# Delta rule: the spread keys stored component-outermost instead of component-innermost

**Profiler page.** One profiled execution on the slowest core, in us unless ns is written; L12 is line 12 of the kernel. 1 busy time (PEld: TensorE's weight loads), 2 busy tenths in 40 slices (PEclk: granted clock), 3 DMA queues, 4 the chain that ended last, 5 costly groups with the idle time before them and its releaser, 6 DMA issues. The chain is left out here.

```text
span 728.0 us, 9147 instructions
## 1 busy us (share of the span) xinstructions
PE 635.2 (87%) x3389; PEld 369.6 (51%) x3391; DVE 454.6 (62%) x823; ACT 276.9 (38%) x453; POOL 339.6 (47%) x285
## 2 busy tenths in 40 slices
PE   3649898999998899999686588889999788989997
PEld 2616444444434344444263455756777664858843
DVE  5672455677845557775378826789999433374790
ACT  2101255545553355556137147643443125430000
POOL 4400104798992088898400040029998002355880
PEclk8555799999999999999889778799999776699999
DMA  7000000000000000000000000000000023000000
GB/s 196 18 0 1 0 1 1 1 1 1 1 0 1 0 1 1 1 1 1 0 1 0 1 0 1 0 1 0 1 0 1 4 88 108 1 0 2 1 0 29
DMA packets 12514, 8.54 MB, mean 12 GB/s; under 512 B 4075, under 2 KB 11445, under 8 KB 12469
## 3 DMA queue, kind: packets, MB, share of 16 engines
q1 hardware_dynamic: 11045, 7.26, 3.6%
q10 hardware_dynamic: 1040, 0.52, 0.2%
q0 software_dynamic: 384, 0.17, 0.1%
HBM read 7.42 MB, written 0.52 MB: 11 GB/s over the span
## 5 line engine op out<-in xcount | busy, mean ns | idle before, releaser
L728 DVE TENSOR_REDUCE peaks<-bank 128x2 f32<-128x1024 f32 (+1 forms) x80 | 91.3, 1141 | 62.2 <-PE bank L859 49.7
L645 ACT ACTIVATE probs<-bank 128x1024 f32<-128x1024 f32 (+1 forms) x80 | 78.4, 1022 | 58.8 <-PE bank L899 48.8
L917 PE MATMUL bank<-probs,values 128*64 128x512 f32 (+1 forms) x320 | 78.8, 607 | 0.0
L574 POOL TENSOR_TENSOR prob_sums<-prob_sums,probs 128x1024 f32<-128x1024 f32 x32 | 75.7, 2365 | 6.5 <-ACT probs L645 5.1
L1474 POOL TENSOR_TENSOR dr_asked<-dr_state,queries 128x512 f32<-128x512 f32 x32 | 48.9, 1527 | 57.7 <-ACT dr_state L1580 57.4
L748 DVE RECIPROCAL sum_inverse<-squared 128x256 f32<-128x256 f32 x32 | 55.0, 1735 | 21.5 <-ACT squared L657 21.5
L571 POOL TENSOR_TENSOR prob_sums<-probs 128x1024 f32<-128x1024 f32 x16 | 38.0, 2376 | 58.9 <-ACT probs L645 58.9
L1580 ACT ACTIVATE dr_state<-bank 128x256 f32<-128x256 f32 x64 | 24.5, 383 | 48.9 <-DVE dr_padded L1697 40.6
L1861 PE MATMUL bank<-dr_xn,identity 128*128 128x256 f32 x128 | 42.2, 412 | 0.7 <-DVE dr_xn L1710 0.6
L1858 PE MATMUL bank<-dr_state,identity 128*128 128x256 f32 x128 | 39.7, 392 | 1.8 <-DVE queries L1680 1.0
L2162 POOL TENSOR_TENSOR routed_x_low<-scored_low,expert_mask 128x512 fp32r<-128x512 f32 x16 | 25.0, 1568 | 29.2 <-PE bank L2331 19.6
(11 more groups left out here) (407 smaller groups left out, 1338.7 us busy)
## 6 DMA issues: line engine op xcount, KB each, us to landing
x_wkv<-in_L_xattn_Wkv SPq DMA_DIRECT2D x2, 512.0 KB, 6.1
rt_raw<-in_L_ffn_rt_gate SPq DMA_DIRECT2D x1, 1024.0 KB, 6.0
rt_raw<-in_L_ffn_rt_up SPq DMA_DIRECT2D x1, 1024.0 KB, 8.6
x_rows<-in_x ACTq DMA_DIRECT2D x1, 512.0 KB, 4.0
x_wq<-in_L_xattn_Wq SPq DMA_DIRECT2D x1, 512.0 KB, 4.0
x_wo<-in_L_xattn_Wo SPq DMA_DIRECT2D x1, 512.0 KB, 8.1
ffn_w<-in_L_ffn_w SPq DMA_DIRECT2D x2, 256.0 KB, 5.4
out<-out_rows SPq DMA_DIRECT2D x2, 256.0 KB, 2.6
```

The source lines that it names most:

```text
L574: s.pool(nc.gpsimd.tensor_tensor(total, total, probs[:, side, kt, :, :], ALU.add))
L645: a(probs[0:w, n % 2, kt, :, :], bank[0:w, at:at + 2, :], ACT.Exp).then_inc(sem("probs_ready"), 1)
L728: v.tensor_reduce(target, source, AX.X, ALU.max).then_inc(sem("max_taken"), 1)
L917: ins = mm(bank[at, OUT, :], values[0:w, kt, j * P + hh * DH0:j * P + (hh + 1) * DH0], probs[0:w, n % 2, kt, hh, :], start=kt == 0, stop=k ...
```

**Old kernel.**

| what | value |
|---|---|
| time, median of 3 | 724.14 us |
| the profiled execution: its time, its span | 729.72 us, 728.0 us |
| granted TensorE clock, mean | 0.888 |
| busy: TensorE, VectorE, ScalarE, GpSimd | 635.2, 454.6, 276.9, 339.6 us |
| VectorE in the token loop, L1697, L1704, L1710 | 64 instructions each |

**Task.**

```python
def _delta_rule(q, k, v, beta):            # b, 16 heads, 512 tokens, 8 components
    q = q * dk ** (-0.5)
    S0 = jnp.zeros((b, h, dk, dv))
    def step(S, inp):
        q_t, k_t, v_t, b_t = inp
        v_new = (v_t - jnp.einsum('bhd,bhdm->bhm', k_t, S)) * b_t[..., None]
        S = S + jnp.einsum('bhd,bhm->bhdm', k_t, v_new)
        o_t = jnp.einsum('bhd,bhdm->bhm', q_t, S)
        return (S, o_t)
```

**Change tried.** The buffer of the spread keys is laid out as (component, chunk, token) instead of (chunk, token, component), as that of the queries is. The copies of both engines now write 32 contiguous tokens per chunk, where before they wrote elements 8 apart; the loop reads the 8 components of a token's key at a step of 32 x 32 = 1024 elements, where before they were side by side. The size of the buffer stays, and the scratch views of it are taken over the flat buffer as before.

```diff
--- before.py
+++ after.py
@@ -1392,7 +1392,7 @@
         lengths = sb("lengths", [P, 2, TILES, HEADS, 1])
         wide = sb("wide_lengths", [P, 2, TILES, HEADS, DH])
         values = sb("dr_values", [P, INST, CHUNK, 2])
-        keys8 = sb("keys8", [P, INST, CHUNK, DH])
+        keys8 = sb("keys8", [P, DH, INST, CHUNK])
         queries8 = sb("queries8", [P, DH, INST, CHUNK])
         S = sb("dr_state", [P, STEPS, INST, 2, DH])
 
@@ -1407,7 +1407,7 @@
         folded = sb("dr_folded", [P, STEPS, DH // 2, INST, 2])
         starts = sb("dr_starts", [P, INST, 1, DH])
 
-        keys_flat = keys8[:, :, :, :].rearrange("p i c d -> p (i c d)")
+        keys_flat = keys8[:, :, :, :].rearrange("p d i c -> p (d i c)")
 
         sums = s.bank[:, 4:8, :].rearrange("p k n -> p (k n)")
         tokens = sums.rearrange("p (s i k) -> p i s k", i=INST, k=2)
@@ -1544,7 +1544,7 @@
                     m = 16 * n + DH * b + d
                     act.wait_ge(sem("spread_done"), m + 1)
                     at = slice(b * CHUNKS, (b + 1) * CHUNKS)
-                    a(queries8[:, d, at, :] if n else keys8[:, at, :, d],
+                    a((queries8 if n else keys8)[:, d, at, :],
                       bank[:, m % 4, :].rearrange("p (c s) -> p c s", s=CHUNK), ACT.Copy
                       ).then_inc(sem(("keys_spread", "queries_spread")[n]), 1)
 
@@ -1669,7 +1669,7 @@
                     for d in range(1, DH, 2):
                         m = DH * b + d
                         dve.wait_ge(sem("spread_done"), m + 1)
-                        v.tensor_copy(keys8[:, b * CHUNKS:(b + 1) * CHUNKS, :, d],
+                        v.tensor_copy(keys8[:, d, b * CHUNKS:(b + 1) * CHUNKS, :],
                                       bank[:, m % 4, :].rearrange("p (c s) -> p c s", s=CHUNK)
                                       ).then_inc(sem("odd_keys_spread"), 1)
                     low_part(0, b, 2 + b + 1)
@@ -1687,7 +1687,8 @@
                 state_shape = [P, CHUNKS, 2, DH]
 
                 def key(token, b):
-                    return keys8[:, halves[b], token:token + 1, :].to_broadcast(state_shape)
+                    return (keys8[:, :, halves[b], token:token + 1].rearrange("p d i o -> p i o d")
+                            .to_broadcast(state_shape))
 
                 def read_state(token, b):
 
```

**Estimate beforehand.** The prediction took VectorE to bound the token loop. From 724.1 us it subtracted 3.3 us for the stores and added 27.5 us for the scattered reads: 748.3 us, given as 748 us, range 737 to 757 us.

**After the run.** Slower: a run takes 2.8% more time than it did.

The changed kernel takes 741.41 us (median of 4 executions, 739.41 to 747.01) against 723.49 us before: slower by a ratio of 1.0276, 95% interval 1.0216 to 1.0336, that is by 17.9 us. The profiled execution has a span of 745.3 us, against 728.0 us before.

The account below looks back on a forecast made before the run.

Parts of the forecast that it names:

- VectorE bounds the loop: Token loop: VectorE is busy 74.74 of 78 us and waits for almost nothing, so longer instructions move the end.
- What the contiguous stores give: Ahead of the loop: 8 VectorE key copies drop from 1148 to 688 ns, 3.7 us busy time, 3.3 us counted.
- What a scattered read costs: Token loop: 128 products read key components 4096 bytes apart, 0.17 to 0.23 us more each; 27.5 us taken.
- strided sum: Read witness: a sum over 128 elements 32 bytes apart, 373 ns against 287 side by side, 0.67 ns more per element.
- strided copy: Key copies ahead of the loop: 512 elements written 32 bytes apart, 1148 ns against 688 side by side, 0.90 ns per element.
- The other side: Token loop: the key operand's port fetches one element per cycle whatever the step; loop unchanged, 720.8 us; chance about one in five.

**Why the prediction was right, and what was mis-sized.**

**The main cause.** The change lets the token loop of the delta rule read the 8 components of a key 4096 bytes apart instead of side by side. Each of the 128 products that read a key grew from about 422 to about 608 ns, VectorE is the bound of that loop, and the loop grew from 78.3 to 99.4 us. The elements cost more because each lies alone in its piece of 16 bytes: read at a step of 8 bytes, where two share such a piece, the product took 418 ns, and at 16 bytes, where none do, 591 ns. With the new stores but the old side-by-side reads the kernel took 722.31 us (ratio 0.9961); with the old stores but the scattered reads it took 744.03 us (ratio 1.0270). The whole loss is the reads'.

**VectorE bounds the loop.** Right. The forecast held that it waits for almost nothing, so that longer instructions move the end. Its busy time grew by 21.2 us and the loop by 21.1 us; its waits for others stayed at 1.0 us before the products. TensorE's matmuls of the update had waited 0.6 us for VectorE's products and now waited 11.7 us, and GpSimd's product with the queries, which had waited twice for a kept state, now waited 22 times (57.4 us in all before, most of it ahead of the loop, 69.4 us after): they gained slack, as forecast.

**What the contiguous stores give.** The sign was right, the size only in part. Forecast were 3.3 us, of 3.7 us of busy time of VectorE. Its 8 key copies went from 1148 to 687 ns each, its busy time between the first of them and the loop fell by 3.8 us (14.23 to 10.45 us), and the loop started 2.9 us earlier in the changed kernel's profile, which looks like a hit. But TensorE's granted clock ahead of the loop was 0.90 in the kernel before and 1.00 there. With the new stores at a clock of 0.90 the same stretch took 16.55 us instead of 17.90: 1.3 us are gained, and the key copies wait 3.4 us for TensorE's spreads instead of 1.8. So at an equal clock some two thirds of the busy time that went turned into waits, where the forecast let 0.4 of 3.7 us do so. The kernel with the new stores and the old reads took 2.3 us less than the kernel before. The forecast also left out ScalarE's copies, which write the other half of the keys and fell from 1189 to 599 ns.

**What a scattered read costs.** The mechanism was right, and the size was this prediction's weak term: 27.5 us forecast, 21.1 us measured, which is 6.4 of the 6.9 us between 748.3 and 741.41 us. There are two reasons. The extra cost was 187 ns per product, 187 / 256 = 0.73 ns per element, between the 0.67 of the strided sum and the 0.90 of the strided copy; the forecast leaned towards the copy, a write, although the sum was the only read. And 128 x 187 ns = 23.9 us of longer durations became only 21.1 us, because consecutive instructions of VectorE overlap at their ends, and the longer ones overlap more: the durations of its 192 instructions add up to 83.2 us before and 107.1 us after, and the overlaps in them to 8.1 and 10.7 us. Each product cost the loop 165 ns. With the strided sum's 0.67 ns the term would have been 128 x 256 x 0.67 ns = 22 us and the time 742.8 us; that nearness would have been part luck, as the lower price would have stood in for the overlap that the sum leaves out.

**The other side.** The rival held that the second operand's port fetches one element per cycle whatever the step, and ended at 720.8 us. It was refuted by the products themselves: 425 ns side by side, 606 ns at the step where nothing but the read was changed, with the same key operand and the same first operand in PSUM.

**What it was not.** Not the power of two: with a step of 4112 bytes instead of 4096 the products took 611 and 614 ns and the kernel 744.87 us, a ratio of 1.0272 to the kernel before. Not mainly contention: with GpSimd's own scattered reads of the queries made contiguous, VectorE's products still took 588 ns and the kernel 741.81 us, a ratio of 1.0244; the 20 ns per product that this took away were not resolved in the whole time. It is the distance of neighbouring elements: at 8 bytes 418 ns, at 12 bytes 511 ns, at 16 bytes 591 ns, at 32 bytes 621 ns. By the Trainium skill, Advanced Engine Details and Errata, section Memory Cachelines, two hits on a 16-byte line absorb its latency and one does not; these four numbers agree with it.

**What to carry to other kernels.**

A layout has one price where it is written and one where it is read; count the elements on each side, and ask which of them the bounding engine touches in its critical stage. Here 8 x 512 = 4,096 scattered stores per partition on VectorE, and as many on ScalarE, were traded for 128 x 256 = 32,768 scattered reads, inside the one loop that VectorE bounds. Where VectorE must read fp32 from SBUF at a step, a step of two elements (8 bytes) cost nothing here, three (12 bytes) 0.34 ns per element, and four or more 0.65 to 0.8 ns. The extra duration of one instruction is not yet what a saturated engine loses: here 187 ns per product became 165 ns of the loop, as instructions overlap at the ends. And a gain read from one pair of profiles needs their clocks beside it: 1.6 of the 2.9 us ahead of the loop went with the granted clock.

**What the runs showed of the hardware.**

- Stores made contiguous took what other contiguous stores take: 1148 to 687 ns for VectorE's copies of 512 elements, 1189 to 599 ns for ScalarE's. A write at a step of 32 bytes costs 0.90 ns per element on VectorE and (1189 - 599) / 512 = 1.15 ns on ScalarE, more than VectorE's scattered read at 0.65 to 0.73 ns.
- A scattered operand also slows GpSimd: its product of 512 elements took 1275 ns with side-by-side queries and 1527 to 1566 ns with scattered ones, 0.49 ns per element at the least. So the queries' layout, which the change copied, is itself not free. In the changed kernel, where GpSimd waits 22 times for a kept state, making it side by side did not resolvably change the time (a ratio of 1.0244 to the kernel before, against 1.0276); in the kernel before it was not tried.
- Scattered reads of two engines disturb each other, most of all when both step by 4096 bytes: VectorE's update products took 581 ns outside GpSimd's product and 646 ns inside, and GpSimd's 1566 ns. With VectorE's step at 4112 bytes they took 601 and 622 ns, and GpSimd's 1530 ns. VectorE's side-by-side reads beside GpSimd's scattered ones were hardly touched: in the kernel before the products took 412 to 427 ns throughout, and GpSimd's 1527 ns. The Trainium skill, SBUF — State Buffer, section Who interferes with whom, says that a VectorE instruction with at most one SBUF input, outside the modes that use two ports, does not contend with GpSimd. These products have one (the other operand is in PSUM), and the side-by-side reads agree; the scattered ones do not, and there the measurement decides.
